# The two middle rounds of attention: a loop run twice, or the rounds written out

**Profiler page.** How to read it: one execution, slowest core, us unless ns; L and a number is a source line. 1 busy time by engine, 2 the same in 40 slices (tenths; PEclk the granted TensorE clock), 3 DMA queues, 4 the chain that set the end, 5 groups by cost and what they waited for, 6 DMA issues and landing times.

```text
span 932.4 us, 16784 instructions
## 1 busy us (share of the span) xinstructions
PE 747.2 (80%) x5139; PEld 405.1 (43%) x5139; DVE 546.9 (59%) x1410; ACT 509.6 (55%) x1204; POOL 367.0 (39%) x276
## 2 busy tenths in 40 slices
PE   3406986898996988998899899998888899999900
PEld 2203321233341443433433333325566699999900
DVE  3773389656488775478866555654144144444445
ACT  1104764778855667784477787765243344444405
POOL 4471135310544416344543320325145055555554
PEclk9856787799998989998899999979999999999955
DMA  6960000000000001000000300003001322222172
GB/s 173 97 164 1 1 1 1 1 2 1 1 2 1 2 1 47 5 1 1 1 2 24 115 1 1 2 15 122 1 4 49 90 72 68 68 71 77 42 191 90
DMA packets 43298, 37.49 MB, mean 40 GB/s; under 512 B 6247, under 2 KB 38290, under 8 KB 43058
## 3 DMA queue, kind: packets, MB, share of 16 engines
q1 hardware_dynamic: 38214, 26.79, 12.3%
q0 software_dynamic: 4608, 9.51, 3.1%
q10 hardware_dynamic: 396, 0.22, 0.1%
HBM read 21.76 MB, written 16.88 MB: 41 GB/s over the span
## 4 chain that ended last, share of the span: by engine, by line
PE 52%; DVE 20%; ACT 10%; issue 8%; POOL 5%; DMA 2%; SPq 1%; DVEq 0%; ACTq 0%; POOLq 0%
PE ps L537 11%; PE ps L523 8%; PE ps L737 8%; PE ps L727 7%; ACT probs L813 7%; DVE ps L1190 5%; PE ps L580 3%; DVE qk_n L1135 2%; PE ps L609 2%; PE ps L615 2%; DVE q_mem L1129 2%; PE ps L547 2%; PE ps L563 2%; POOL rows L989 2%; PE ps L720 1%
## 5 line engine op out<-in xcount | busy, mean ns | idle before, releaser
L813 ACT ACTIVATE probs<-ps 128x512 f32<-128x512 f32 (+4 forms) x768 | 322.4, 509 | 120.5 <-DVE ps L1190 78.8
L1190 DVE TENSOR_TENSOR ps<-ps,bias_near 128x256 f32<-128x256 f32 (+1 forms) x576 | 183.5, 381 | 95.8 <-PE ps L523 91.5
L523 PE MATMUL ps<-qt_mem,kt_mem 64*128 64x512 bf16 (+3 forms) x768 | 164.6, 354 | 56.1 <-ACT probs L813 40.4
L537 PE MATMUL ps<-probs,v_one 128*9 128x512 f32 (+3 forms) x1536 | 177.3, 536 | 0.5 <-ACT probs L813 0.5
L523 PEld LDWEIGHTS ps<-qt_mem,kt_mem 64*128 64x128 bf16 x768 | 46.2, 94 | 186.2 <-ACT probs L813 158.2
L1022 POOL DMA_INDIRECT picked<-kt_mem,qt_mem x80 | 79.1, 989 | 93.1 <-DVE kt_mem L1410 79.5
L849 ACT ACTIVATE k_mem<-ps,k_mem 128x256 f32<-128x256 f32 x160 | 67.1, 470 | 86.7 <-PE ps L727 85.7
L989 POOL DMA_INDIRECT rows<-stage,idx x64 | 61.8, 966 | 79.2 <-DVE idx L1286 60.9
L884 POOL TENSOR_TENSOR k_mem<-qk_n,ones_f 128x1024 bf16<-128x1024 f32 (+1 forms) x24 | 61.0, 2542 | 65.4 <-DVE qk_n L1113 64.2
L1410 DVE TENSOR_SCALAR kt_mem<-ps,qt_mem 128x128 f32<-128x128 f32 x80 | 24.4, 347 | 71.2 <-PE ps L737 71.2
L776 ACT COPY qt_mem<-ps 128x1024 bf16<-128x1024 bf16 x32 | 32.6, 1018 | 55.6 <-PE ps L580 55.5
(11 more groups left out here) (192 smaller groups left out, 1193.5 us busy)
## 6 DMA issues: line engine op xcount, KB each, us to landing
qt_mem<-rows SPq DMA_DIRECT2D x40, 130.0 KB, 2.2
bias_line<-y SPq DMA_DIRECT2D x1, 3072.0 KB, 34.4
xs<-in_x SPq DMA_DIRECT2D x4, 512.0 KB, 6.5
bias_near<-bias_line SPq DMA_DIRECT2D x1, 2048.0 KB, 8.3
q_mem<-in_moe_w SPq DMA_DIRECT2D x1, 2048.0 KB, 8.4
bias_near<-in_moe_w SPq DMA_DIRECT2D x1, 2048.0 KB, 10.8
qt_mem<-picked SPq DMA_DIRECT2D x4, 512.0 KB, 7.0
kt_mem<-picked SPq DMA_DIRECT2D x4, 512.0 KB, 7.2
```

What stands on the lines that cost most here:

```text
L523: nc.tensor.matmul(ps[:, BANK_SCORES + s % SCORE_SLOTS, lo:CHUNK], k_t[part, pair, P * j:P * (j + 1)], q_t[part, pair, CHUNK * qc + lo:CHU ...
L537: mm = nc.tensor.matmul(ps[32 * h:32 * h + HD + 1, BANK_O, lo:CHUNK], v_one[:, j, GROUP * g + h, :], probs[:, (GROUP * i + h) % PROB_SLOTS ...
L813: nc.scalar.activation(probs[:, slot, lo:CHUNK], ps[:, bank, lo:CHUNK], ACT.Exp).then_inc(exp_done, 1)
L1190: nc.vector.tensor_tensor(bank, bank, bias_near[:, head, off:off + hi - lo], ALU.add).then_inc(near_added, 1)
```

**Starting point.**

- median of 3 runs: 938.01 us (935.02 to 939.41)
- the profiled execution's own time: 934.25 us
- its span: 932.4 us
- TensorE busy (matmul): 747.2 us, 80%
- VectorE busy: 546.9 us, 59%
- ScalarE busy: 509.6 us, 55%
- GpSimd busy: 367.0 us, 39%
- first matmul of scores of rounds 1, 2 and 3: at 220.99, 368.80 and 514.49 us
- instructions fetched by DMA: 0.98 MB (0.64 and 0.34 by queue)

**Reference program.**

```python
xn = _rms_norm(x, ln1_w)
q, k, v = (xn @ W for W in (Wq, Wk, Wv))           # split in 16 heads
q, k = _normalize_kq(q), _normalize_kq(k)
attn = (einsum('bqhd,bkhd->bhqk', q, k) + bias) * scale
attn = softmax(where(causal, attn, -1e6))
y = einsum('bhqk,bkhd->bqhd', attn, v) @ Wo + x
z = relu(_rms_norm(y, ln2_w) @ W1) @ W2
x = layernorm(x + z + y)
# then, of every token: softmax router, top 2 of 8 experts,
# y = gelu(x @ W1[e] + b1[e]) @ W2[e] + b2[e], weighted, plus the shared expert
x = layernorm(x + moe(x))
```

**Modification.** On each of the four engines the loop over rounds 1 and 2 becomes two calls of the same function, one behind the other, with v a constant. What is computed, its order on each engine and the buffers are the same.

```diff
@@ TensorE
             pe.wait_ge(later_loaded, LATER)
             pe.wait_ge(weights_scaled, 2)
-            with pe.Fori(1, BATCH - 1) as v:
+            for v in range(1, BATCH - 1):
                 round_(v, True, True, True)
             round_(BATCH - 1, False, True, True)
@@ ScalarE
-            with act.Fori(1, BATCH - 1) as v:
+            for v in range(1, BATCH - 1):
                 round_(v, True, True, True)
@@ GpSimd
-            with pool.Fori(1, BATCH - 1) as v:
+            for v in range(1, BATCH - 1):
                 round_(v, True, True, True)
@@ VectorE
-            with dve.Fori(1, BATCH - 1) as v:
+            for v in range(1, BATCH - 1):
                 round_(v, True, True, True)
```

**Outcome.** Faster: a run takes 0.65% less time than it did.

The changed kernel took 931.24 us (median of 6 runs, 929.43 to 932.88), the kernel before, timed beside it, 937.1 us (median of 6, 935.02 to 940.67). The ratio is 0.9935 with a 95% interval of 0.991 to 0.996: about 6 us or 0.65% less. The forecast was 925 us, 915 to 934.

What follows compares the result with a forecast made beforehand. Rounds 1 and 2 were taken as bound by TensorE, ScalarE and VectorE handing score blocks on in turn with little slack. Gains of 4.9 and 8 us sum to 13 us, giving 925 us, range 915 to 934.

Steps and rivals of the forecast that it cites:

- First step: At the jump back ending round 1: TensorE's 3.27 us hole goes, and the lower clock behind it, 4.9 us gained.
- The 1.6 us for the clock: Behind the hole, TensorE's 5.12 us busy at granted clock 0.69 takes 1.6 us more than at full clock.
- Second step: In rounds 1 and 2, ALU instructions ahead of waits go; of 24 us excess issue over round 3, 8 us removable.
- The strongest way to the other side: Rounds 1 and 2: denser TensorE, clock 0.05 lower, fetch stalls; costs 15 us, about 943 us; slower by over 0.5%: 0.05.

**Why the prediction was right about the direction and off by half in size.**

The prediction was 13 us of gain, as a sum of 4.9 us for the loop's jump back and 8 us for the ALU instructions of the thresholds. Measured were 5.9 us (937.1 to 931.2 us), and in a second timing of 12 runs a ratio of 0.9963, some 3.5 us. The time of 931.2 us lies within the stated 915 to 934 us because that range was wide: one of its two terms was there, the other was not.

**Main cause, shown: the jump back at the end of round 1.** In the kernel before, TensorE's queue took 3.65 us for the branch that it took at the end of round 1, and 0.08 us for the one it did not take at the end of round 2; VectorE's and ScalarE's queues branched in less than 0.1 us and then executed nothing for 3.3 and 3.1 us. Source view of the loop's line on TensorE, VectorE and ScalarE in the kernel before (operation, count, duration in ns as least/median/most, first and last start in us):

```profile
L704 PEldq FUSED_REGOPS  x2: 50/50/50, 220.5 to 368.6; - x2
L704 PEldq ALU_OP  x2: 32/32/32, 364.8 to 513.8; - x2
L704 PEldq COMPARE_BRANCH  x2: 76/1862/3647, 364.9 to 513.9; - x2
...
L1346 DVEq FUSED_REGOPS  x2: 63/63/63, 220.6 to 368.5; - x2
...
L1346 DVEq COMPARE_BRANCH  x2: 55/64/72, 365.1 to 514.1; - x2
...
L838 ACTq FUSED_REGOPS  x2: 50/53/56, 221.0 to 368.9; - x2
...
L838 ACTq COMPARE_BRANCH  x2: 40/47/54, 365.7 to 514.7; - x2
```

In the four profiles of kernels without a jump (the straight kernel, and one that keeps its thresholds in registers but jumps nowhere, twice each), rounds 1 and 2 together took 287.9, 290.6, 289.6 and 289.8 us, mean 289.5 us. In the four with the jump on all engines, on TensorE alone (twice) or on the other three alone, they took 293.5, 294.3, 292.2 and 294.8 us, mean 293.7 us. That is 4.2 us, and no profile of the one kind reaches the other. With a wait of 3.2 us put at the boundary of the straight kernel, without any jump, it took 938.2 us, no less than the kernel with the loop (937.05 us beside it). That the engines stood for instructions is argued from the trace: in the kernel before, three transfers of instructions run between the branch at 364.9 us and TensorE's next instruction at 368.6 us, and the straight kernel has none from 360 to 367 us.

In the total time the jump by itself shows less well. The kernel that only loses the jump and keeps its thresholds in registers took 935.6 and 935.5 us, ratios of 0.9994 and 0.9993 to the kernel before with intervals down to 0.997, at most some 3 us of gain. 0.6 us of what is missing are the reads of its loop bounds; the rest is open.

The Trainium skill, "Runtime: NRT & Kernel Launch", section "Instruction fetch mechanics", says that fetching ahead is sequential, and that a taken branch to a place outside the part that is held has to wait for a DMA of the target. The trace agrees: on TensorE 3.65 us taken with the long body (some 2150 instructions in the trace), 0.08 us not taken, 0.2 us taken in the loops of the shared expert and the expert tiles (85 to 450 instructions), transfers of instructions in the hole, and no hole where the rounds follow in a straight line.

**First step, the hole and the clock behind it, 4.9 us: the hole was right, the clock was not seen.** The 3.3 us of idle time vanished, and the two rounds gained 5.6 us in the first profile and 2.9 us in the second of the changed kernel, 4.2 us by the means above. The hole alone bears that out: round 1 took 144.4 us without a jump and 148.3 us with one on TensorE, both means, 3.9 us. The 1.6 us for the clock took 5.12 us of work at a clock of 0.69. But 0.69 is the mean over a window of 8 us of which 2.8 us were the hole itself, at 1.00; from 368.80 to 374 us, while TensorE worked, it was 0.52, nearly the lower level (0.50, 1.2 GHz), which lasted for 6.8 us. By that reading the term would have been 2.5 us. In the changed kernel the clock is at 1.00 there, and yet round 2, in which this stretch lies, was no shorter without a jump (mean 145.1 us of four) than with one on TensorE (145.1 us of three). What the clock gave back at this place is not seen at the end of the round. Window of the kernel before (length, busy us of TensorE, its weight loads, VectorE, ScalarE, GpSimd, granted clock, DMA share, GB/s):

```profile
368.80:374.00 5.20, 5.12 (x32) 1.63 (x32) 4.04 (x10) 3.91 (x12) 3.02 (x4) 0.52 0.19 58
```

**Second step, "I take some 8 us as really removable": this is the term that failed.** It took issue in the chain of waits for time. With the thresholds kept in registers and only the jump away, the two rounds took 289.6 and 289.8 us, with constants 287.9 and 290.6 us: the means, 289.7 and 289.25 us, differ by 0.45 us, less than two profiles of one kernel do. With constants on VectorE, ScalarE and GpSimd and the loop left on TensorE alone, 12 runs gave a ratio of 0.9998 to the kernel before (four runs earlier had given 0.995). In the total, the kernel with registers and no jump stood 1.6 us above the straight one beside it, 0.6 us of which its reads explain, so some 1 us for the registers is not excluded; 8 us are. Issue in the chain fell by 14 us all the same, from 36.1 to 21.9 us over the two rounds. At one place where VectorE adds four blocks, 0.55 us of issue and 0.12 us of ALU instructions became 0.09 us of gain: there the queue executed the ALU instructions while the engine was still busy with the add before, and the chain only labels that stretch otherwise. Waits of other kinds took the name over. Round 3 was a poor yardstick as well, since it has no preparation of a next batch. Nor did the change take the instructions ahead of waits away altogether: 1866 ALU instructions went, but 376 semaphore instructions came in.

**The strongest way to the other side, a lower clock and new stalls of fetching: not seen.** The granted clock of rounds 1 and 2 stayed (0.93 and 0.94 against 0.93 and 0.92 in their main parts, 0.92 and 0.90 in the second profile), and no new hole came in at the boundaries. The "about 943 us" of this case does not follow from its own numbers either: 15 us on top of the forecast 925 us are 940 us.

**Not settled.** Behind round 3 both profiles of the changed kernel are some 3 us longer than that of the kernel before (from round 3's first scores to the end 420.8 and 421.6 against 417.9 us), with a granted clock of 0.98 against 1.00 from 640 to 890 us. The kernel with the loop on TensorE alone shows the same in one of its two profiles (417.6 and 421.7 us), so it is not tied to the change by these runs. The four other profiles are at 417.1 to 419.0 us. It eats into the gain: from round 1's first scores to the end, the four profiles without a jump took 709.4 us in the mean (708.2 to 712.2), the four with one 712.3 us (711.4 to 713.9), which is 2.9 us where the rounds alone gave 4.2, and the two kinds overlap. Why the part behind the rounds varies so was not looked into. Open is, too, why the kernel with registers and no jump is no faster in total than 935.5 us: the 0.6 us for the reads of its loop bounds is read from their place in the trace, and was not run by itself.

**What to carry to other kernels.**

A hardware loop over a long body cost 3 to 4 us here for its jump back, at the same moment on TensorE, VectorE and ScalarE. Writing out TensorE alone, or the others alone, left the two rounds at 292 to 295 us; it was won when all were written out. So look at this in a loop of few, long iterations before one of short ones, where TensorE's jump took 0.2 us. The register arithmetic of the thresholds cost some 1 us of 936 us at the most here; at the place looked at, the queue ran it behind a busy engine. Issue in a chain of waits is a place to look, not an amount to win: compare the distance between two fixed instructions of the same work before pricing it.

**What the runs showed of the hardware that was not expected.**

- The 3.3 us hole sits on each engine separately. TensorE's shows up as the duration of the branch (3647 ns), those of VectorE and ScalarE as nothing at all in the queue between a branch of 0.05 to 0.07 us and its next instruction 3.1 to 3.6 us later. GpSimd, whose body is short (70 to 80 instructions in a round, against some 670 on ScalarE and 530 on VectorE; its loop branched at 374.3 us and went on at 374.4 us), had none.
- The same kernel's runs scatter by 3 to 8 us (929.4 to 932.9 us, 931.8 to 935.4 us, 934.1 to 941.9 us), along with the mean granted clock of the run: 0.896 went with 931.8 us and 0.885 with 935.4 us in 12 runs of the changed kernel. Four runs were too few to tell 933 from 937 us.
